# GNN layers on one core: normalized node rows made in the edge stage, sums on VectorE

## What was changed

The edge stage now also loads x for all 98 node tiles, two per edge tile, beginning four turns ahead of the first edge tile, with a ring of eight buffers. VectorE takes their statistics, ScalarE normalizes them in place, and SyncE stores them to a new table S. The perceptron stage loads S where it loaded x; its statistics, roots and normalizing steps are gone, and the addition of AGG moves from GpSimd to VectorE.

```diff
--- before.py
+++ after.py
@@ -253,8 +253,13 @@
 def gine_edges(nc, g):
 
 
-    N, flat, F = g.NTE, g.EP // P, 2 * K
+    N, M, flat, F, X, AHEAD = g.NTE, g.NTN, g.EP // P, 2 * K, 8, 4
     fills = g.NP // (TILE * K)
+
+    def two_dense(n, steps):
+        for t in (2 * (n + AHEAD), 2 * (n + AHEAD) + 1):
+            lane(t, M, steps)
+
     with Phase(nc, "gine_edges_") as m:
         idx = g.idx
         nxt = m.sb("nxt", [P, SUB, N], I32)
@@ -262,9 +267,11 @@
         rowi, rowf, marks = m.sb("rowi", [P, 3, flat], I32), m.sb("rowf", [P, 3, flat]), m.sb("marks", [P, 2, flat])
         ident, eps, zero = m.sb("ident", [P, P]), m.sb("eps", [P, 1]), m.sb("zero", [P, K * TILE])
         hs, ea, rows = m.sbs("hs", [P, SUB, D], n=F), m.sbs("ea", [P, SUB, D], n=6), m.sbs("rows", [P, TILE])
+        x = m.sbs("x", [P, SUB, D], n=X)
         keep, sumT = m.sbs("keep", [P, TILE], n=4), m.sbs("sumT", [P, TILE], n=3)
         turned, msgT, back = ([m.ps(f"{n}{j}", [P, TILE]) for j in range(2)] for n in ("turned", "msgT", "back"))
-        norm = Norm(m, "norm")
+        norm, dense = Norm(m, "norm"), Norm(m, "dense", ring=X)
+        x_in, s_made, s_out = m.sems("x_in", X), m.sem("s_made"), m.sems("s_out", X)
         src_in, dst_in, rows_in, steps, idx_made, keep_made, stored = (
             m.sem(n) for n in ("src_in", "dst_in", "rows_in", "steps", "idx_made", "keep_made", "stored"))
         ea_in, keep_in, own = m.sems("ea_in", 6), m.sems("keep_in", 4), m.sem("own")
@@ -296,7 +303,19 @@
                     past(sp, scanned, n - 3)
                     sp.dma_start(keep[n % 4][:, :], edge_span(g.KEEP, n, P)).then_inc(keep_in[n % 4], 16)
 
-                sweep(N, [(-4, load), (-2, load_keep)])
+                def load_x(d):
+                    past(sp, s_out[d % X], 16 * (d // X))
+                    sp.dma_start(x[d % X][:, :, :], node_rows(g.x, d)).then_inc(x_in[d % X], 16)
+
+                def store_s(d):
+                    sp.wait_ge(s_made, d + 1)
+                    sp.dma_start(node_rows(g.S, d), x[d % X][:, :, :]).then_inc(s_out[d % X], 16)
+
+                for n in range(-AHEAD - 2, N + 4):
+                    two_dense(n, [(4, store_s), (-2, load_x)])
+                    lane(n, N, [(-4, load), (-2, load_keep)])
+                for r in range(X):
+                    sp.wait_ge(s_out[r], 16 * len(range(r, M, X)))
 
             @block.gpsimd
             def _(pool):
@@ -366,7 +385,15 @@
                     dve.tensor_tensor_scan(sumT[n % 3][:, :], keep[n % 4][:, :], msgT[n % 2][:, :],
                                            sumT[(n - 1) % 3][:, TILE - 1:TILE], ALU.mult, ALU.add).then_inc(scanned, 1)
 
-                sweep(N, [(3, scan), (1, lambda n: norm.scales(dve, n % K, n + 1)), (0, moments)])
+                def dense_stats(d):
+                    dve.wait_ge(x_in[d % X], 16 * (d // X + 1))
+                    past(dve, s_made, d - X + 1)
+                    dense.take_stats(dve, x[d % X], d % X)
+
+                for n in range(-AHEAD, N + 4):
+                    lane(n, N, [(3, scan), (1, lambda n: norm.scales(dve, n % K, n + 1)), (0, moments)])
+                    two_dense(n, [(2, lambda d: dense.scales(dve, d % X, d + 1)), (0, dense_stats),
+                                  (1, lambda d: dense.moments(dve, d % X, d + 1))])
 
             @block.tensor
             def _(pe):
@@ -412,7 +439,13 @@
                     past(act, agg_out[n % K], agg0 + 64 * (n // K) if n >= K else 0)
                     act.activation(rows[n % K][:, :], back[n % 2][:, :], ACT.Copy).then_inc(rows_made, 1)
 
-                sweep(N, [(3, relu), (0, lambda n: norm.root(act, n % K, n + 1, eps)), (1, normalize), (5, copy_back)])
+                def normalize_dense(d):
+                    act.wait_ge(dense.shift_done, d + 1)
+                    dense.apply(act, x[d % X], x[d % X], d % X, ACT.Relu).then_inc(s_made, 1)
+
+                for n in range(-AHEAD, N + 5):
+                    lane(n, N, [(3, relu), (0, lambda n: norm.root(act, n % K, n + 1, eps)), (1, normalize), (5, copy_back)])
+                    two_dense(n, [(1, lambda d: dense.root(act, d % X, d + 1, eps)), (3, normalize_dense)])
 
 
 def gine_mlp(nc, g):
@@ -425,24 +458,23 @@
         ident = m.sb("ident", [P, P])
         w1, w2, b1, b2 = m.sb("w1", [D, D]), m.sb("w2", [D, D]), m.sb("b1", [D, 1]), m.sb("b2", [D, 1])
         gamma, beta, eps = m.sb("gamma", [D, 1]), m.sb("beta", [D, 1]), m.sb("eps", [P, 1])
-        x, agg, h, s = (m.sbs(n, [P, SUB, D]) for n in ("x", "agg", "h", "s"))
+        agg, h, s = (m.sbs(n, [P, SUB, D]) for n in ("agg", "h", "s"))
         sT, hidT, yT = m.sbs("sT", [P, TILE]), m.sbs("hidT", [P, TILE]), m.sbs("yT", [P, TILE])
         y_stats, y_mv, y_std = m.sb("y_stats", [P, g.NTN, 6]), m.sb("y_mv", [P, 2]), m.sb("y_std", [P, 1])
         turned, hid, y = ([m.ps(f"{n}{j}", [P, TILE]) for j in range(2)] for n in ("turned", "hid", "y"))
...
-        norm = Norm(m, "norm", apart=True)
...
         with nc.Block() as block:
             @block.sync
             def _(sp):
                 def load(k, i):
                     r, n = k % RING, i * NB + k
-                    sp.dma_start(x[r][:, :, :], node_rows(g.x, n)).then_inc(tile_in[r], 16)
+                    sp.dma_start(h[r][:, :, :], node_rows(g.S, n)).then_inc(tile_in[r], 16)
                     sp.dma_start(agg[r][:, :, :], node_rows(g.AGG, n)).then_inc(tile_in[r], 16)
...
@@ -467,16 +499,9 @@
             def _(pool):
                 make_identity(pool, ident, ident_made, cleared)
 
-                def add(k, i):
-                    r, n = k % RING, i * NB + k
-                    past(pool, turned_done, n + 1 - RING)
-                    pool.wait_ge(h_made, n + 1)
-                    pool.tensor_tensor(flat(s[r]), flat(h[r]), flat(agg[r]), ALU.add).then_inc(s_made, 1)
-
                 pool.iota(self_row[:, :, :], pattern=[[1, rows_each], [0, 16]], base=0, channel_multiplier=rows_each).then_inc(self_made, 1)
                 pool.iota(edge_row[:, :, :, :], pattern=[[TILE, g.NTE], [1, 2], [0, 16]], base=g.NP, channel_multiplier=SUB).then_inc(edge_made, 1)
                 for n in range(g.NTN):
-                    add(n % NB, n // NB)
                     if n == 0:
                         pool.wait_ge(edge_made, 1)
                         wait_alone(pool, self_out, 16, steps_own)
@@ -489,10 +514,11 @@
                 dve.memset(eps[:, :], EPS).then_inc(eps_set, 1)
                 dve.wait_ge(weights_in, 6 * 16)
 
-                def take_stats(k, i):
-                    r = k % RING
+                def add(k, i):
+                    r, n = k % RING, i * NB + k
                     dve.wait_ge(tile_in[r], 32 * (turns(k, i) + 1))
-                    norm.take_stats(dve, x[r], r)
+                    past(dve, turned_done, n + 1 - RING)
+                    dve.tensor_tensor(flat(s[r]), flat(h[r]), flat(agg[r]), ALU.add).then_inc(s_made, 1)
 
                 def copy_y(k, i):
                     r, n = k % RING, i * NB + k
@@ -505,12 +531,7 @@
                     dve.wait_ge(yT_made, n + 1)
                     dve.bn_stats(out=y_stats[:, bass.ds(n, 1), :].rearrange("p t c -> p (t c)"), in_=yT[k % RING][:, :]).then_inc(y_measured, 1)
 
-                pipeline(dve, nb, NB, [
-                    (0, take_stats),
-                    (9, copy_y),
-                    (1, lambda k, i: norm.moments(dve, k % RING, i * NB + k + 1)),
-                    (3, lambda k, i: norm.scales(dve, k % RING, i * NB + k + 1)),
-                    (9, measure_y)])
+                pipeline(dve, nb, NB, [(0, add), (3, copy_y), (4, measure_y)])
 
                 dve.wait_ge(y_measured, g.NTN)
                 used = g.NTN
@@ -565,12 +586,6 @@
                 act.wait_ge(eps_set, 1)
                 act.wait_ge(weights_in, 6 * 16)
 
-                def normalize(k, i):
-                    r, n = k % RING, i * NB + k
-                    act.wait_ge(norm.shift_done, n + 1)
-                    past(act, s_made, n + 1 - RING)
-                    norm.apply(act, h[r], x[r], r, ACT.Relu).then_inc(h_made, 1)
-
                 def copy_turned(k, i):
                     n = i * NB + k
                     act.wait_ge(turned_done, n + 1)
@@ -583,9 +598,7 @@
                     past(act, y_done, n + 1 - RING)
                     act.activation(hidT[k % RING][:, :], hid[k % 2][:, :], ACT.Relu, bias=b1[:, :]).then_inc(hidT_made, 1)
 
-                pipeline(act, nb, NB, [
-                    (0, lambda k, i: norm.root(act, k % RING, i * NB + k + 1, eps)),
-                    (2, normalize), (4, copy_turned), (6, hidden)])
+                pipeline(act, nb, NB, [(0, copy_turned), (1, hidden)])
                 act.wait_ge(mv_ready, 1)
                 act.activation(y_std[:, :], y_mv[:, 1:2], ACT.Sqrt, bias=eps[:, :]).then_inc(y_root, 1)
 
@@ -1996,7 +2009,7 @@
 def build(nc, g, phases=99):
     g.NTN, g.NTE = g.NP // TILE, g.EP // TILE
```

(7 more changed lines are left out.)

## The computation

```python
h = jnp.maximum(_layernorm(x, axis=-1), 0.0)
x = x + _L0_gnn_ref(h, edge_attr_128, ...)

def _L0_gnn_ref(node_feats, edge_feats, W1, b1, W2, b2, gamma, beta, src, dst):
    msg = jax.nn.relu(node_feats[src] + edge_feats)
    agg = jax.ops.segment_sum(msg, dst, num_segments=n_nodes)
    h = node_feats + agg
    h = jax.nn.relu(h @ W1.T + b1) @ W2.T + b2
    mean, var = jnp.mean(h, axis=0), jnp.var(h, axis=0)
    return (h - mean) * jax.lax.rsqrt(var + BN_EPS) * gamma + beta
```

## The kernel as it stood

| | before |
|---|---|
| time, median of 3 | 4635.77 us |
| profiled execution: time, span | 4636.25 us, 4634.5 us |
| PE, DVE, ACT, POOL busy | 71%, 69%, 56%, 63% of the span |
| DMA | 942.99 MB, mean 203 GB/s |
| gine_mlp_x <- x and gine_mlp_agg <- AGG | 98 transfers of 256 KB each |
| AGG <- gine_edges_zero | 14 transfers of 1792 KB, 36.1 us to landing |

### One profiled run, no edit

How to read it: one execution, slowest core, us unless ns; L and a number is a source line. 1 busy time by engine, 2 the same in 40 slices (tenths; PEclk the granted TensorE clock), 3 DMA queues, 4 the chain that set the end, 5 groups by cost and what they waited for, 6 DMA issues and landing times. The chain is left out here.

```text
span 4634.5 us, 66260 instructions
## 1 busy us (share of the span) xinstructions
PE 3307.0 (71%) x15560; PEld 1990.1 (43%) x15560; DVE 3210.8 (69%) x10235; ACT 2604.3 (56%) x7608; POOL 2915.7 (63%) x2865
## 2 busy tenths in 40 slices
PE   2544288688888699985987999678856559973332
PEld 2444133477777334333663343245522235553331
DVE  2322299688888578876876888679978868863332
ACT  2322299588888577763774777446667725530000
POOL 6777677488887677756877875135577400037776
PEclk7766599899999899997998999889978879975555
DMA  8433388567776466656984545299979957653331
GB/s 327 117 98 87 120 282 279 179 239 243 238 243 216 152 213 209 215 171 199 327 269 135 166 157 163 79 311 334 328 257 346 325 143 230 225 174 98 98 96 53
DMA packets 549485, 942.99 MB, mean 203 GB/s; under 512 B 86253, under 2 KB 170248, under 8 KB 547204
## 3 DMA queue, kind: packets, MB, share of 16 engines
q1 hardware_dynamic: 481252, 800.20, 51.4%
q0 software_dynamic: 65856, 113.13, 9.2%
q10 hardware_dynamic: 2016, 25.69, 1.3%
HBM read 563.37 MB, written 381.14 MB: 204 GB/s over the span
## 5 line engine op out<-in xcount | busy, mean ns | idle before, releaser
L1163 DVE TENSOR_TENSOR conv_logits_leaky<-conv_logits_z,conv_logits_sloped 128x512 f32<-128x512 f32 x784 | 516.8, 687 | 111.7 <-ACT conv_logits_sloped L1097 103.1
L1097 ACT ACTIVATE conv_logits_sloped<-conv_logits_z 128x512 f32<-128x512 f32 x784 | 459.4, 596 | 176.3 <-PE conv_logits_z L1059 121.2
L1438 PE MATMUL conv_aggregate_part<-conv_aggregate_weighed,conv_wlc 128*128 128x512 f32 x784 | 360.1, 603 | 38.9 <-DVE conv_aggregate_weighed L1520 38.9
L1059 PE MATMUL conv_logits_z<-conv_logits_hdT,conv_logits_wsum 128*128 128x512 f32 x784 | 367.2, 612 | 15.1 <-DVE conv_logits_leaky L1163 13.1
L1066 PE MATMUL conv_logits_z<-conv_diffT,conv_logits_wl 128*128 128x512 f32 x784 | 352.9, 593 | 0.0
L748 PE MATMUL node_chain_o<-node_chain_ident,node_chain_biasT 128*128 128x128 f32 x784 | 220.5, 281 | 118.8 <-ACT node_chain_hT L844 117.2
L749 PE MATMUL node_chain_o<-node_chain_wmean,node_chain_hT 128*128 128x128 f32 x1568 | 273.8, 277 | 0.0
L1520 DVE TENSOR_TENSOR conv_aggregate_weighed<-conv_aggregate_alpha,conv_diffT 128x512 f32<-128x512 f32 x392 | 256.0, 713 | 10.0 <-DMA conv_aggregate_alpha<-ALPHA 10.0
L1930 PE MATMUL mean_edges_turned<-mean_edges_ident,mean_edges_hs 128*128 128x128 f32 x196 | 54.5, 434 | 278.0 <-DMA mean_edges_hs<-H,idx 278.0
L113 POOL DMA_INDIRECT gat_logits_hs<-H,idx x196 | 212.6, 1085 | 59.9 <-issue 58.0
L1972 DVE SCALAR_TENSOR_TENSOR mean_edges_rows<-mean_edges_back,mean_edges_half,mean_edges_base 128x128 f32<-128x128 f32 x196 | 55.3, 344 | 275.8 <-DMA out<-mean_edges_rows,idx 266.7
(11 more groups left out here) (297 smaller groups left out, 10609.0 us busy)
## 6 DMA issues: line engine op xcount, KB each, us to landing
conv_aggregate_alpha<-ALPHA SPq DMA_DIRECT2D x392, 256.0 KB, 5.2
HX<-node_chain_hx SPq DMA_DIRECT2D x98, 512.0 KB, 3.2
AGG<-gine_edges_zero ACTq DMA_DIRECT2D x14, 1792.0 KB, 36.1
gine_mlp_x<-x SPq DMA_DIRECT2D x98, 256.0 KB
gine_mlp_agg<-AGG SPq DMA_DIRECT2D x98, 256.0 KB
YT<-gine_mlp_yT SPq DMA_DIRECT2D x98, 256.0 KB, 4.4
node_chain_x<-x SPq DMA_DIRECT2D x98, 256.0 KB, 3.2
node_chain_yT<-YT SPq DMA_DIRECT2D x98, 256.0 KB, 2.7
```

The costliest lines, as they stand in the source:

```text
L1059: pe.matmul(z[h][:, :], wsum[:, h * D:(h + 1) * D], hdT[j % 3][:, :], start=True, stop=True).then_inc(z_done[0], 1)
L1097: act.activation(sloped[(H * (2 * j + c) + h) % S][:, :], z[h][:, :], ACT.Copy, scale=SLOPE).then_inc(sloped_made[c], 1)
L1163: dve.tensor_tensor(leaky[H * c + h][:, :], z[h][:, :], sloped[(H * (2 * j + c) + h) % S][:, :], ALU.max).then_inc(leaky_made[c], 1)
L1438: last = pe.matmul(part[n % 2][:, :], g.wlc[:, h * D:(h + 1) * D], weighed[n % 2][:, h, :], start=(h == 0), stop=(h == H - 1))
```

## On the chip

The kernel now needs 0.51% less time.

The changed kernel takes 4611.2 us (median of 4 runs, 4609.12 to 4618.7) against 4637.48 us before (median of 4): ratio 0.9949, 95% interval 0.9935 to 0.9964, which is about 26 us less. The profiled execution took 4618.7 us, the longest of its four; its span is 4616.9 us, 17.6 us under the span of before.

A forecast was written before the change was run, and what follows sets the result against it. GpSimd was taken to bound the edge stage, and ScalarE, then TensorE, the perceptron stage. About 47 us gained there against 47 to 50 lost at the edge stage's start sum to about zero: 4638 us, between 4608 and 4672.

The forecast's parts named there:

- the price of a tile on TensorE: Perceptron stage: TensorE's 42.51 us over 17.7 tiles is 2.4 us each; 2.5 us per tile expected instead of 2.82.
- That TensorE comes next: Perceptron stage: once ScalarE's normalizing work is taken out, TensorE is the next limit, at 2.4 us per tile.
- The allowance for transfers: Perceptron stage: with transfers at 0.87 of their time already, 2.5 us per tile is expected over TensorE's 2.4.
- That the addition left GpSimd: Perceptron stage: GpSimd's add and its wait for the stored table no longer hold the start; total gain about 47 us.
- The price in the edge stage: Edge stage: first scatter at 140 us instead of 93, end 47 to 50 us later; loop 9.3 us, under GpSimd's 10.3.
- the end of the zero fill: Edge stage: before the change, the first scatter comes at about 93 us, when the zero fill is done.
- loads on the same queue: Edge stage start: four turns of node tiles and their loads stand ahead of the first edge tile, slow beside the fill.

## Review

### Why the prediction was wrong

The forecast was no change, 4638 us: 47 us gained in the perceptron stage and 47 to 50 us lost at the start of the edge stage. Measured were 4611.2 us against 4637.48, 0.5% less.

**The main cause of the measured outcome** is a perceptron stage that gained 72 us, from 311.9 to 239.7, where 47 were forecast. With this half of the change alone, the edge stage as before and the rows' normalizing left out, the kernel took 4561.8 us against 4636.11. The start of the edge stage took 43 us of it back, and a stage that nobody edited another 11.5.

**The step that failed is the price of a tile on TensorE.** The forecast read 42.51 busy us for 17.7 tiles as 2.4 us of work per tile, and took 2.5 us as the new period because transfers were already at 0.87 of their time. The period is 2.20 us in the steady stretches and 2.25 on the whole, with TensorE busy 50.00 of 50 us; the granted clock is 1.00 (the level of 2.4 GHz) in the steady stretch of both kernels. Against the old period of 2.81 that is 54 us over the stage's tiles, where the forecast had 0.32 x 98 = 31; at the start and the end of the stage it had 16, and 18 were measured. So the mis-sized term is this one, by 23 us. TensorE had been waiting for ScalarE in between, and its busy time covered part of that: from the start of the first matrix product to that of the second it was 1.43 us before, with 0.40 shown as idle, and 0.86 after. By the shortest steps between its products a tile is 2.14 us of work; in most tiles of the changed kernel the turning waits a little for VectorE's addition on top of that. That TensorE comes next was right, and its price was not. TensorE's weight loads show the true proportion: they went from 18.76 to 24.37 us in 50, by 1.30, and the tiles from 17.7 to 22.7, by 1.28, while the busy time of the products went up by only 1.18. The Trainium skill warns of this in "Perfetto Trace Analysis", section Identifying the Most-Contended Engine: the busy share of matrix products is no good measure of how close TensorE is to its limit, as they are pipelined, and the busy share of weight loads is a better one. The trace agrees, by the numbers just given; the busy time erred upwards here, 2.40 us per tile where the work is 2.14.

**The allowance for transfers was not needed.** With the load of the edge sums left out the transfers fell from 358 to 242 GB/s, and the steady period stayed 2.20 us; over the whole stage 7 us hung on it. A share of 0.87, and even of 1.03, was no limit here.

**That the addition left GpSimd was worth more than was said of it.** The forecast named it only for the start of the stage, and there it was right: it had 16 us for the start and the end, and 18 were measured. But the lower rate needed it as well. With the addition back on GpSimd the kernel took 4652.35 us, 0.3% more than before the change, and the stage lost 35 of its 72 us: 18.5 at the start, and 16.5 by a period of 2.44 us per tile, which is one addition and one scatter on GpSimd. ScalarE's relief uncovers GpSimd first and TensorE second, so the change needed both moves.

**The price in the edge stage had about the right size.** Forecast was a first scatter at 140 us instead of 93, the stage's end moved by as much, and a loop of 9.3 us that stays under GpSimd's 10.3. Measured: 132.14 instead of 89.86 us, the last scatter at 568.29 instead of 525.17, and a loop of 9.25 us. From the first scatter to the last it was 436.2 us, and 435.3 before, 1.30 us for each of GpSimd's 335 steps, so GpSimd does set that part. (The 40 instructions in 50 us that the forecast started from would be 1.25 each.) One reading was wrong: the forecast put the first scatter at the end of the zero fill, but in both kernels it starts 1.3 us after ScalarE has copied the first tile's sums. It is the chain of the first edge tile that came later.

With the node tiles beginning four turns after the first edge tile, the same work and the same bytes, the first scatter starts at 96.65 us, the last at 532.07, and the kernel takes 4576.93 us: only the start was lost. Two waits stand in that start. Node tiles go ahead of the first edge tile in VectorE's order, and VectorE waits 27.68 us for the seventh. And SyncE issues in program order: its first store to S waits 30.7 us for ScalarE, which issues the fill until 34.4 us, so the marks that the scans need are stored at 50.20 us instead of 5.86. The forecast spoke of loads on the same queue and not of this store; no run moved it alone. With the node tiles beginning together with the first edge tile, the marks go out first, and the stage gains 13 us: VectorE still waits 41.04 us for the first node tile, whose load SyncE issues only at 39.63 us, after 31.4 us of waiting for the marks to land.

Beside the fill a node load is slow as well: the seventh was issued at 41.67 us and used at 79.05, while over the whole stage such a load lands in 4.0 us (median, page of the changed kernel). The Trainium skill, "DMA: Bandwidth & Descriptors", section Queues, rings and completion order, says that each transfer engine takes turns between queues by whole packets. By the profile's own queue rows before the change, the fill moved 25.69 MB in 2016 packets, 12.7 KB each, and SyncE's queue 800.20 MB in 481252, 1.7 KB each over the whole kernel, which is consistent with loads that crawl beside the fill; no run changed the size of the fill's pieces, so this reason was not shown.

**One cost was not foreseen at all.** The aggregation stage of the second convolution, which nobody edited, lasts 382.3 instead of 370.8 us. With S declared behind the other tables it lasts 368.4 us. This term was missing from the sum and went against the gain; why the place of a table matters stays open. With the kernel's other stages unchanged (0.2 us in all) the traces close: 43.3 - 72.2 + 11.5 - 0.2 = -17.6 us in the profiled executions, and the medians differ by 26 us, as the profiled run of the changed kernel was the longest of its four. The forecast missed by no more than 27 us because its errors cancel in part: the perceptron stage gained 25 us more and the edge stage lost 4 to 7 less than forecast, and the 11.5 us hid some of that.

### What to carry to other kernels

Where TensorE waits, the busy time of its matrix products can cover part of the wait: here it said 2.40 us per tile where the work was 2.14. Take the distances between starts of products that wait for nothing, or a stretch where the engine has no idle time. When one engine is relieved, work out the next limit for each engine from its own instructions per tile, GpSimd with all that it has to issue included. Work put under another engine's shadow is cheap only once that engine runs: here it cost 43 us when it began four turns ahead of the first edge tile, and 7 us when it began four turns behind it. In a queue that issues in program order, look for a store that waits for another engine: it holds every transfer behind it, here the marks of the scans for 44 us.

### What the runs showed of the hardware

A new table of 25.7 MB (50,176 rows of 512 bytes) declared ahead of the others made a stage whose transfers are under way 0.98 to 1.00 of its time 3% longer, 379 to 383 us in the five traces with S in front against 368 to 371 us in the three without it there, at 326 instead of 333 to 339 GB/s, though none of its instructions changed. A 256 KB store of that stage took 5.3 to 5.6 us to land (medians of the traces) instead of 4.9 to 5.1.
